# A three-layer graph network on one core: two node tables in turn, the next layer's neighbour sums between the last group's products, and a second product spread over four PSUM banks

### What does this kernel compute?

```python
def _gin_layer(h, src, dst, W1, b1, W2, b2, eps, gamma, beta):
    agg = jax.ops.segment_sum(h[src], dst, num_segments=N_NODES)
    z = (1.0 + eps) * h + agg
    m = jax.nn.relu(z @ W1 + b1) @ W2 + b2
    return jax.nn.relu(_layer_norm(m + h, gamma, beta))

for l in range(3):
    h = _gin_layer(h, src, dst, W1[l], b1[l], W2[l], b2[l], eps[l], gamma[l], beta[l])
x = _layernorm(x + h)
```

### Which lines change?

- `TAB` and `NEXT` become `TABS[0]` and `TABS[1]`: layer l reads `TABS[l % 2]`, and `rest` writes `TABS[(l + 1) % 2]` and raises `s_tab` for each group of tiles. The copies at the start of a layer are gone, and in the last layer the split too. The first table is split from `X` in five pieces.
- All three `eps` are loaded once, ahead of the rest; the own term of the next layer's first group is formed before the last `rest` of a layer.
- `neighbour_sum` can go over a part of the source tiles. Around the last group of layers 0 and 1 TensorE's order is: next layer's sums (half 0) over tiles 0 to 9, `first`, tiles 10 to 19, `last`, half 1 over tiles 0 to 19, and then tiles 20 to 24 of both halves with the own term.
- `last` puts its five products at four places, columns 0 and 512 of PSUM tensors 2 and 3. Only the fifth waits for VectorE to have read one of them.

```diff
--- before.py
+++ after.py
@@ -544,9 +544,9 @@
         sp.dma_start(C[:, q, :, :], view[q, bass.ds(j, 1), :, :, :].rearrange("a p s c -> (a p) s c")).then_inc(s_in[q], 16)
 
 
-def neighbour_sum(pe, TAB, C, ps, fb, width, s_in, s_out, round_, last, own, ready=None):
-
-    for s in range(TILES):
+def neighbour_sum(pe, TAB, C, ps, fb, width, s_in, s_out, round_, last, own, ready=None, tiles=range(TILES), own_at=ST):
+
+    for s in tiles:
         q = s // ST
         if fb == 0 and s % ST == 0:
             pe.wait_ge(s_in[q], 16 * (round_ + 1))
@@ -559,7 +559,7 @@
             m = pe.matmul(ps[:, 512:512 + REST], w, C[:, q, s % ST, HALF:SW], start=first, stop=end, skip_group_check=True)
         if last and s % ST == ST - 1 and q < ST - 1:
             m.then_inc(s_out[q], 1)
-        if s == ST:
+        if s == own_at:
             own()
     return m
 
@@ -583,25 +583,28 @@
     s_cin, s_cout = [n_(f"c_in{q}") for q in range(ST)], [n_(f"c_out{q}") for q in range(ST)]
     s_full, s_free = [n_(f"full{k}") for k in range(4)], [n_(f"free{k}") for k in range(4)]
     X = K["X"]
-    NW = 7
+    NW = 6
+    s_eps = n_("eps")
 
     def second(i):
 
-        return (2, 4, 1 + i // 2) if i % 2 == 0 else (3, 3, 1 + i // 2)
+        return 2 + i % 2, 4 - i % 2, 1 + i // 2, (0, 0, 512, 512, 0)[i], 2 if i == 4 else 1
 
     with nc.sbuf_tensor("gin_h", [P, TILES, D], F32) as H:
-        with nc.sbuf_tensor("gin_tab", [P, TILES, 2 * D], F16) as TAB, \
-                nc.sbuf_tensor("gin_next", [P, TILES, 2 * D], F16) as NEXT, \
+        with nc.sbuf_tensor("gin_tab", [P, TILES, 2 * D], F16) as TAB0, \
+                nc.sbuf_tensor("gin_next", [P, TILES, 2 * D], F16) as TAB1, \
                 nc.sbuf_tensor("gin_c", [P, ST, ST, SW], F16) as C, \
                 nc.sbuf_tensor("gin_w1", [P, 2, D], F32) as W1, nc.sbuf_tensor("gin_w2", [P, 2, D], F32) as W2, \
                 nc.sbuf_tensor("gin_b1", [P, 2], F32) as B1, nc.sbuf_tensor("gin_rows", [P, 3, D], F32) as RW, \
-                nc.sbuf_tensor("gin_eps", [P, 1], F32) as EPS, nc.sbuf_tensor("gin_eps1", [P, 1], F32) as EPS1, \
+                nc.sbuf_tensor("gin_eps", [P, LAYERS], F32) as EPS, nc.sbuf_tensor("gin_eps1", [P, LAYERS], F32) as EPS1, \
                 nc.sbuf_tensor("gin_own", [P, ST, D], F32) as OWN, nc.sbuf_tensor("gin_hb", [P, ST, D], F32) as HB, \
                 nc.sbuf_tensor("gin_r", [P, ST, D], F32) as R, \
                 nc.sbuf_tensor("gin_zt", [P, 2, SW], F32) as ZT, nc.sbuf_tensor("gin_ut", [P, 2, SW], F32) as UT, \
                 nc.sbuf_tensor("gin_st", [P, ST, 6], F32) as S, nc.sbuf_tensor("gin_mv", [P, ST, 2], F32) as MV, \
                 nc.sbuf_tensor("gin_sd", [P, ST], F32) as SD, nc.sbuf_tensor("gin_rs", [P, ST], F32) as RS, \
                 nc.Block() as block:
+            TABS = (TAB0, TAB1)
+
             @block.sync
             def _(sp):
                 with sp.Fori(0, LAYERS) as l:
@@ -610,9 +613,10 @@
 
             @block.gpsimd
             def _(pool):
+                pool.dma_start(EPS[:, :], row_bc(A["L0_gnn_eps"][0:LAYERS])).then_inc(s_eps, 16)
                 for l in range(LAYERS):
-                    pool.wait_ge(s_layer, l + 1)
-                    pool.dma_start(EPS[:, :], row_bc(A["L0_gnn_eps"][l:l + 1])).then_inc(s_w, 16)
+                    if l:
+                        pool.wait_ge(s_layer, l)
                     for dst, name in ((W1, "L0_gnn_W1"), (W2, "L0_gnn_W2")):
                         pool.dma_start(dst[:, :, :], A[name][l].rearrange("(k p) n -> p k n", p=P)).then_inc(s_w, 16)
                     pool.dma_start(B1[:, :], A["L0_gnn_b1"][l]).then_inc(s_w, 16)
@@ -629,19 +633,19 @@
             def _(dve):
                 ch = Chain(dve, s_self)
 
-                def own(j):
-                    ch(dve.tensor_scalar(OWN[:, :, :], H[:, bass.ds(j * ST, ST), :], EPS1[:, 0:1], None, ALU.mult))
+                def own(l, j):
+                    ch(dve.tensor_scalar(OWN[:, :, :], H[:, bass.ds(j * ST, ST), :], EPS1[:, l:l + 1], None, ALU.mult))
                     dve.sem_inc(s_own, 1)
 
-                def rest(j, g):
+                def rest(l, j, g):
 
                     tiles = bass.ds(j * ST, ST)
                     mine = H[:, tiles, :]
                     ch(dve.tensor_tensor(HB[:, :, :], mine, RW[:, 0:1, :].broadcast_to([P, ST, D]), ALU.add))
                     for i in range(ST):
-                        k, per, nth = second(i)
+                        k, per, nth, at, _ = second(i)
                         dve.wait_ge(s_full[k], per * g + nth + 1)
-                        ch(dve.tensor_tensor(R[:, i, :], HB[:, i, :], PS[k][:, 0:D], ALU.add))
+                        ch(dve.tensor_tensor(R[:, i, :], HB[:, i, :], PS[k][:, at:at + D], ALU.add))
                         dve.sem_inc(s_free[k], 1)
                     norm_stats(ch, dve, R, S, MV, ST)
                     dve.sem_inc(s_mv, 1)
@@ -653,34 +657,37 @@
                     ch(dve.tensor_tensor(R[:, :, :], R[:, :, :], RW[:, 1:2, :].broadcast_to([P, ST, D]), ALU.mult))
                     ch(dve.tensor_tensor(R[:, :, :], R[:, :, :], RW[:, 2:3, :].broadcast_to([P, ST, D]), ALU.add))
                     ch(dve.tensor_scalar(R[:, :, :], R[:, :, :], 0.0, None, ALU.max))
-                    ch.run(dve.tensor_copy(mine, R[:, :, :]))
-                    split16(ch, dve, R[:, :, :], NEXT[:, tiles, 0:D], NEXT[:, tiles, D:])
-
-                dve.sem_inc(s_layer, 1)
-                split16(ch, dve, X[:, :, :], NEXT[:, :, 0:D], NEXT[:, :, D:])
+                    ch(dve.tensor_copy(mine, R[:, :, :]))
+                    if l < LAYERS - 1:
+                        NEXT = TABS[(l + 1) % 2]
+                        split16(ch, dve, R[:, :, :], NEXT[:, tiles, 0:D], NEXT[:, tiles, D:])
+                        dve.sem_inc(s_tab, 1)
+
+                for q in range(ST):
+                    t = slice(q * ST, (q + 1) * ST)
+                    split16(ch, dve, X[:, t, :], TAB0[:, t, 0:D], TAB0[:, t, D:])
+                    dve.sem_inc(s_tab, 1)
                 dve.wait_ge(s_h, 1)
-                ch.reset()
-                with dve.Fori(0, LAYERS) as l:
-                    for q in range(ST):
-                        ch(dve.tensor_copy(TAB[:, q * ST:(q + 1) * ST, :], NEXT[:, q * ST:(q + 1) * ST, :]))
-                        dve.sem_inc(s_tab, 1)
+                dve.wait_ge(s_eps, 16)
+                ch(dve.tensor_scalar(EPS1[:, :], EPS[:, :], 1.0, None, ALU.add))
+                own(0, 0)
+                for l in range(LAYERS):
+                    dve.wait_ge(s_full[1], l * NST + 1)
+                    own(l, 1)
                     dve.wait_ge(s_w, 16 * NW * (l + 1))
-                    dve.sem_inc(s_taken, 1)
-                    ch(dve.tensor_scalar(EPS1[:, :], EPS[:, :], 1.0, None, ALU.add))
-                    own(0)
-                    dve.wait_ge(s_full[1], l * NST + 1)
-                    dve.sem_inc(s_taken, 1)
-                    own(1)
                     ch.reset()
                     with dve.Fori(0, NST - 2) as j:
                         g = l * NST + j
                         dve.wait_ge(s_full[1], g + 2)
                         dve.sem_inc(s_taken, 1)
-                        own(j + 2)
-                        rest(j, g)
+                        own(l, j + 2)
+                        rest(l, j, g)
                         ch.reset()
-                    for j in (NST - 2, NST - 1):
-                        rest(j, l * NST + j)
+                    rest(l, NST - 2, l * NST + NST - 2)
+                    if l < LAYERS - 1:
+                        dve.wait_ge(s_full[1], (l + 1) * NST)
+                        own(l + 1, 0)
+                    rest(l, NST - 1, l * NST + NST - 1)
                     dve.sem_inc(s_layer, 1)
                     ch.reset()
                 for a in range(0, TILES, ST):
@@ -718,10 +725,9 @@
                     act.wait_ge(s_mv, g + 1)
                     act.activation(SD[:, :], MV[:, :, 1], ACT.Sqrt, bias=K["eps"][:, 0:1]).then_inc(s_sd, 1)
 
-                with act.Fori(0, LAYERS) as l:
-                    sums(l * NST)
+                sums(0)
+                for l in range(LAYERS):
                     act.wait_ge(s_w, 16 * NW * (l + 1))
-                    act.sem_inc(s_taken, 1)
                     with act.Fori(0, NST - 2) as j:
                         g = l * NST + j
                         hidden(g)
@@ -733,10 +739,12 @@
                     hidden(g + 1)
                     roots(g)
                     roots(g + 1)
+                    if l < LAYERS - 1:
+                        sums(g + 2)
 
             @block.tensor
             def _(pe):
-                def sums(l, g, fb):
+                def sums(l, g, fb, tiles=range(TILES), own_at=ST):
                     def own():
                         if fb == 0:
                             pe.wait_ge(s_own, g + 1)
@@ -746,8 +754,11 @@
 
                     def ready(q):
```

(41 more changed lines are left out.)

### Where does the old version spend its time?

The page is one execution under the profiler, slowest core; times in us unless marked ns, Lnnn a source line. Parts: engine busy times, 40 slices in busy tenths (PEclk is TensorE's granted clock), DMA queues, the critical chain, the costliest instruction groups (busy, mean ns, idle before and its releaser), DMA issues. The chain is left out here.

```text
span 6466.6 us, 88906 instructions
## 1 busy us (share of the span) xinstructions
PE 3643.2 (56%) x24239; PEld 2656.4 (41%) x24240; DVE 3510.5 (54%) x5907; ACT 1660.1 (26%) x7012; POOL 2721.6 (42%) x2503
## 2 busy tenths in 40 slices
PE   1111112489775111137777686999997867765552
PEld 1111110356552111126565554666665645543332
DVE  3444428542341999977776433122222369995554
ACT  0000002011012111037776100000000359993442
POOL 3777760447540000036664045133221037767773
PEclk9999999999887555568888898999999988887776
DMA  6333320223213111136666133222221147773333
GB/s 219 59 59 59 60 25 3 83 77 109 83 52 139 31 30 26 30 108 191 192 193 149 61 111 113 72 68 84 68 67 58 40 138 229 233 201 93 100 99 105
DMA packets 441885, 632.71 MB, mean 98 GB/s; under 512 B 197178, under 2 KB 323963, under 8 KB 440760
## 3 DMA queue, kind: packets, MB, share of 16 engines
q0 software_dynamic: 176512, 306.93, 18.8%
q1 hardware_dynamic: 178312, 290.98, 14.0%
q10 hardware_dynamic: 86960, 33.59, 2.0%
HBM read 564.11 MB, written 66.96 MB: 98 GB/s over the span
## 5 line engine op out<-in xcount | busy, mean ns | idle before, releaser
L1092 POOL DMA_INDIRECT ge_g<-gat_src,ge_ix x444 | 420.6, 947 | 1219.3 <-PEq L1197 947.3
L373 POOL DMA_INDIRECT counts<-val,idx x392 | 650.0, 1658 | 232.9 <-issue 129.7
L558 PE MATMUL ps<-dc_c,dg_tab 128*128 128x384 f16 x2500 | 693.7, 330 | 50.2 <-DMA dg_tab<-tab 41.9
L559 PE MATMUL ps<-dc_c,dg_tab 128*128 128x256 f16 x2500 | 686.5, 275 | 0.0
L994 DVE CUSTOM_DVE_ANT_0 gm_junk<-gm_ab,gm_mask 128x3200 bf16<-128x3200 f32 x200 | 684.5, 3487 | 0.0
L1959 POOL DMA_INDIRECT as_c<-att_col,ae_ix x416 | 406.5, 977 | 474.0 <-POOLq L123 344.8
L1219 PE MATMUL ps<-ge_m,ge_s 128*128 128x260 f32 x1776 | 496.7, 446 | 185.4 <-ACT ge_m L1190 177.6
L1398 POOL DMA_INDIRECT list<-rec,addr x392 | 385.8, 984 | 423.0 <-POOLq L123 235.4
L352 PE MATMUL ps<-ones,same 128*128 128x1 bf16 x3136 | 124.6, 165 | 764.7 <-DVEq L323 764.7
L1219 PEld LDWEIGHTS ps<-ge_m,ge_s 128*128 128x128 f32 x1776 | 392.5, 225 | 267.7 <-DVE gat_sums L1141 185.0
L2014 ACT ACTIVATE as_j<-as_y 128x129 f32<-128x129 f32 x1664 | 492.4, 298 | 28.5 <-DVE as_y L1987 26.7
(11 more groups left out here) (315 smaller groups left out, 7176.3 us busy)
## 6 DMA issues: line engine op xcount, KB each, us to landing
gin_c<-counts SPq DMA_DIRECT2D x75, 800.0 KB
dc_c<-counts SPq DMA_DIRECT2D x75, 800.0 KB
rows<-src_row SPq DMA_DIRECT2D x49, 512.0 KB, 4.2
rows<-dst_row SPq DMA_DIRECT2D x49, 512.0 KB, 5.1
counts<-zeros SPq DMA_DIRECT2D x25, 800.0 KB, 14.9
gm_c<-counts ACTq DMA_DIRECT2D x25, 800.0 KB, 4.7
tab<-dc_hl POOLq DMA_DIRECT2D x15, 1280.0 KB
ge_lo<-lo SPq DMA_DIRECT2D x74, 192.0 KB
```

Of the source, the lines that this page charges most:

```text
L373: pool.indirect_dma_start(out=T["counts"], out_offset=bass.IndirectOffsetOnAxis(ap=IX[:, h, k:k + 1], axis=0), in_=VA[:, h, k:k + 1], in_o ...
L558: pe.matmul(ps[:, 0:HALF], w, C[:, q, s % ST, 0:HALF], start=first, stop=end, skip_group_check=True)
L559: m = pe.matmul(ps[:, 512:512 + REST], w, C[:, q, s % ST, HALF:SW], start=first, stop=end, skip_group_check=True)
L1092: pool.indirect_dma_start(out=G[:, n % 2, k, :], out_offset=None, in_=T["gat_src"], in_offset=bass.IndirectOffsetOnAxis(ap=IX[:, c:c + 1], ...
```

### How long did it take before?

| | before |
|---|---|
| median of 3 runs | 6475.22 us (6462.07 to 6477.73) |
| the profiled execution, its own time | 6468.63 us |
| its span in the trace | 6466.6 us |
| mean granted clock of TensorE, share of full | 0.855 |
| TensorE busy with matmuls, whole span | 3643.2 us (56%) |
| VectorE busy, whole span | 3510.5 us (54%) |
| this network: its first and last matmul start | 1222.1 us and about 1919 us |
| TensorE, 1471 to 1660 us (inside the second layer): busy, clock | 182.82 of 189 us, 0.98 |
| TensorE, 1660 to 1710 us (second layer to third): busy, clock | 19.82 of 50 us, 0.66 |

### What did the forecast say?

TensorE was taken to set this network's pace, with large gaps at the layers' ends. Gains at boundaries, inside layers, third layer's end and start summed to 73.5 us, giving 6402 us, range 6382 to 6430 us.

### What happened to the run time?

Faster: a run takes 1.2% less time than it did.

The changed kernel takes 6389.15 us (median of 4 runs, 6385.93 to 6394.56) against 6472.01 us (4 runs, 6462.07 to 6477.73) for the kernel before: 82.9 us less, a ratio of 0.9875 with a 95% interval of 0.9859 to 0.989. The forecast was 6402 us.

A forecast was written before the change was run, and what follows sets the result against it.

The forecast's parts named there:

- Boundaries: From one layer's last sums to the next layer's first: 58 us instead of 81.4, at two boundaries 47 us gained.
- work placed into the gaps: TensorE's gaps at layer ends take about 43 us of work: three small products of 4.3 us, 30 us of sums.
- Inside the layers: Second product's bank waits: four banks take most of them, 17 us left after the layer ends, 14 us counted as gain.
- The third layer's end: Gains about 9.5 us: two splits of 3 us left out, 3.5 us of adds no longer interleaved with products.
- The start: Network's start gains only 3 us, since the own term still waits for the whole first split.
- Scatters: GpSimd's scatters need 547.6 us in all, about 183 us a layer, below a layer's new length of about 200 us.
- The way to a slower kernel: TensorE without gaps is granted 0.8 instead of 0.98: 137 us more, 6539 us; slower by over 0.3% given 0.02.

### Why was the prediction right?

The forecast was a gain of 73.5 us, 6402 us; 82.9 us were measured, 6389.15 us. The gain has one main cause and one lesser. With the two tables alone (no new banks, no sums between products) the kernel took 6410.79 us, 51.3 us less than the kernel before, measured beside it at 6462.11: the sums over the first twenty tiles of the next layer no longer wait for the last group's normalization and for a copy of the table, the own term is formed early, and the stretch from one layer's last sums to the next layer's first went from 81.4 to 59.4 us. With the four banks alone it took 6429.69 us, 36.2 us less than 6465.84. The forecast had the waits at the boundaries right; it was short by a cost of the waits inside the layers that it put at nothing, a granted clock that fell behind them.

- **Boundaries: forecast 47 us, found 52.2.** The forecast was a stretch of 58 us, with a wait of some 8 us before tile 15 for a table piece that hangs on a square root taken late, and some 2 us before tile 20. The trace has waits of 8.96 and 2.33 us and 55.7 us in all. That the root is what is waited for was shown by moving it ahead of the last hidden values: the 8.96 us became 0.81, and the kernel took 6354.09 us. One reading of the trace before was inexact: the last 14.63 us of waiting ended with the first fifth of the table's copy, which began at 1692.61 us, not with the last piece of the new table, which was ready at 1691.9 us.
- **What the forecast said did the work at the boundary was only half right.** It put the gain down to work placed into the gaps. With both products of the last group ahead of all the sums, the kernel took 6379.32 us, as fast within the intervals, and its network was only 3.2 us longer of 657.7: TensorE waited 10.16 us at the fifth bank and 0.56 us before tile 20, where the changed kernel waits 8.96 and 2.33 us. The same late square root ends both orders' longest wait. With the root early the order is worth 13 us in the network (646.4 against 633.4 us). The plain order still waits 6.34 us for the fifth bank then. So the sum for a boundary came out near, and most of it is owed to the tables and not to the gaps filled.
- **Inside the layers: forecast 14 us, found 24.9.** This is the term that was mis-sized. The forecast took the idle time that TensorE spends waiting for a bank, 47.3 us less three waits of 10.16, and nothing else. The idle time itself was about right: nine groups, each some 1.7 us shorter without its wait, are 16 us. The step that failed is what it put at nothing: behind a wait of 1.9 us the granted clock fell to half (0.50) in six of the nine groups, and twelve matmuls took about 4.5 us where they took 2.86 us in the other three. That is another 10 us, and both together less 0.9 us of short waits that the changed kernel still has in the third layer are the 24.9 us. Group intervals were 41.9, 40.2 and 41.9 us and became 38.4. With the four banks alone they became 38.4 to 38.5 us too, so it was the waits for a bank that brought the clock down. Of the 16.3 us of "busy" time that the same 300 matmuls lost (87.3 to 71.0), these six groups are some 10, and the layers' ends, at half the clock behind the waits of 10.16 us, the rest. The Trainium skill, Perfetto Trace Analysis, section "Identifying the Most-Contended Engine", says that a matmul's busy share is no good measure of how near an engine is to its limit, as matmuls are pipelined. This case agrees that it is none, for a reason of its own, the clock: before, TensorE was busy 151.39 of 157 us inside the second layer, and the same work then took some 9 us less.
- **The third layer's end: forecast 9.5 us, found 8.9.** Four banks alone gave 2.9 us of it (adds no longer in turn with products), the tables, which leave out two splits, 5.6.
- **The start: forecast 3 us, found 1.3.** From ScalarE's copy of X to the first matmul it is 6.9 us now (1209.66 to 1216.60), where it was 14.5 (1207.69 to 1222.15). But TensorE then waited 1.56 us for a piece of the counts and 2.25 us for the own term, which waits for the whole split, as forecast. What the forecast didn't have is the clock, which fell to half again in the second of these waits: it was 0.50 from 1226 to 1231 us, at 0.53 us for a matmul of 384 columns in place of 0.33.
- **Scatters: no cost, as forecast.** The last issue of all that GpSimd makes beside this network starts at 1838.1 us, before VectorE's last sum of the network at 1851.6.
- **The way to a slower kernel**, a lower granted clock for a TensorE that is busier, did not occur: it was 1.00 over 148 us in which TensorE was busy 147.58 us, against 0.98 before.

### What carries over to other kernels?

Where an engine waits at the end of a pass for a table that it will read in order, a second table, signalled piece by piece, lets it start on the pieces that are ready; here that gave 22 us of 81.4 at each boundary, together with an own term that is formed early. Before work is reordered to fill a gap, follow the wait to its end: while a small instruction of another engine, stuck behind unrelated work in its queue, ends the wait in both orders, the new order moves the gap and gains 1.6 us, and one moved line gave 21 us. A short wait between matmuls can cost more than its length, as the clock can fall behind it: 1.9 us of waiting cost up to 3.4 us here. Take its cost from the distance of two like events and look at the granted clock, not at the idle column alone.

### What did the runs show of the hardware?

The granted clock fell behind every long wait inside this network, and behind some short ones. After 8.96 us of idle time the first matmuls of 384 columns took 0.48 and 0.53 us, against 0.33 us inside a layer; after 6.34 us the fifth product's four matmuls took 2.08 us, where sixteen took 3.72 us before them. After the 1.86 to 1.88 us waits for a bank in the kernel before, twelve matmuls took about 4.5 us in six groups and 2.86 us in three. After 2.33 us at the two boundaries of the changed kernel the clock stayed full; with the square root first it stayed full at the second boundary, and at the first it fell a microsecond or two behind the wait. These are the own term's ten matmuls there, at the first boundary and at the second, and a matmul of the sums right behind the first:

```profile
1440.50 1.61 PE L752 MATMUL ps<-ident,gin_own 128*128 128x128 f32 x10
1441.90 0.53 PE L558 MATMUL ps<-gin_c,gin_next 128*128 128x384 f16 x1
...
1636.99 1.28 PE L752 MATMUL ps<-ident,gin_own 128*128 128x128 f32 x10
```

So the length of one wait doesn't settle it; what does, no run here was made to show. The levels are 1.2 and 2.4 GHz. The Trainium skill, TensorE: Matmul & The Clock Gate, section "The HAM clock gate", tells of the same two rates and of an idle engine going back to the lower; the traces agree, and have the lower one behind short waits too. What the clock gives back with a wait was not steady either: at the second boundary 8.15 us less of waiting brought 9.9 us, at a clock of 1.00, and at the first 8.68 us of wait, cut to 0.73 us, brought 7.9 us, at a clock of 0.96.
